# Reordered centring, variance and lower halves in the feed-forward stage, and the first expert combine split between the last down products

## What was changed

In the feed-forward loop the centring product of chunk i-2 moves from between `up1` and `up2` to behind `up3`. The last chunk's `f_lo3` moves ahead of the residual steps of the chunk before. Behind the loop the order on TensorE becomes variance 0, variance 1, centring 2, centring 3, variances 2 and 3, and ScalarE takes the inverse roots of chunks 0 and 1 ahead of the squares of chunks 2 and 3. In the expert stage the first chunk's combine is split: experts 0 to 3 come behind the down product of expert 6, experts 4 and 5 behind that of expert 7, and 6 and 7 where the whole combine stood; each waits for its own `y_lo` in place of the last one.

```diff
--- before.py
+++ after.py
@@ -189,22 +189,22 @@
     ln_pe, ln_act, ln_dve = layernorm("D")
     for i in range(NCH + 1):
         if i < NCH:
-            pe += [("up0", i), ("up1", i)] + ([("centreD", i - 2)] if i >= 2 else []) + [("up2", i), ("up3", i)]
+            pe += [(f"up{f}", i) for f in range(NF)] + ([("centreD", i - 2)] if i >= 2 else [])
             act += [(s, i) for s in ("gelu0", "gelu1", "f_hi0", "gelu2", "f_hi1", "gelu3", "f_hi2", "f_hi3")]
             if i >= 2:
                 act.append(("sqD", i - 2))
             pool += [("f_lo0", i), ("f_lo2", i)]
-            dve += [("f_lo1", i)]
+            dve += [("f_lo1", i)] + ([("f_lo3", i)] if i == NCH - 1 else [])
         if i:
             pe += [(f"down{f}", i - 1) for f in range(NF)]
             dve += [("ffn_sum", i - 1), ("x_attn", i - 1)]
-        if i < NCH:
+        if i < NCH - 1:
             dve += [("f_lo3", i)]
-    add(pe, [("centreD", 2), ("varD", 0), ("centreD", 3), ("varD", 1), ("varD", 2), ("varD", 3)])
+    add(pe, [("varD", 0), ("varD", 1), ("centreD", 2), ("centreD", 3), ("varD", 2), ("varD", 3)])
     add(pe, one("router"), [("h_turn", t) for t in range(NT // 2)], one("prefix", "totals"), [("h_turn", t) for t in range(NT // 2, NT)], one("slot_turn"),
         [("dispatch", t) for t in range(SCALE_AT)], one("scale_turn"), [("dispatch", t) for t in range(SCALE_AT, NT)], [("e_up", 0), ("e_up", 1)])
     ln_rs = lambda i: [("lnD", i), ("rsD", i)]
-    add(act, [("sqD", 2)], ln_rs(0), [("sqD", 3)], ln_rs(1), ln_rs(2), ln_rs(3), [("h_turned", 0), ("h_turned", 1)], one("r_exp"),
+    add(act, ln_rs(0), ln_rs(1), [("sqD", 2), ("sqD", 3)], ln_rs(2), ln_rs(3), [("h_turned", 0), ("h_turned", 1)], one("r_exp"),
         [("h_turned", 2), ("h_turned", 3)], one("slot_row", "scale_row", "buf0"), [("e_relu", 1)])
     add(dve, ln_dve, one(*R_STEPS[:8]), [("h_turned_lo", 0)], one(*R_STEPS[8:]))
     for t in range(NT):
@@ -215,7 +215,7 @@
             dve.append((SCALE_STEPS[t], 0))
     add(dve, one("buf1"), [("e_relu", 0)])
     for e in range(E0):
-        pe += [("e_down", e)] + ([("e_up", e + 2)] if e + 2 < E0 else [])
+        pe += [("e_down", e)] + ([("e_up", e + 2)] if e + 2 < E0 else []) + [(f"combine{j}", 0) for j in COMBINE_AFTER.get(e, ())]
         act += [("y_hi", e)] + ([("e_relu", e + 2)] if e + 2 < E0 and e + 2 not in RELU_DVE else [])
         dve += [(f"place{(3 * e + j) % E0}", (3 * e + j) // E0) for j in range(2)] + [("y_sum", e), (f"place{(3 * e + 2) % E0}", (3 * e + 2) // E0)] + \
             ([("e_relu", e + 2)] if e + 2 in RELU_DVE else []) + [("y_lo", e)]
@@ -228,7 +228,7 @@
     ln_rs, xb_copy = (lambda i: [("lnE", i), ("rsE", i)]), (lambda i: [("xb0_copy", i), ("xb0_scaled", i), ("xb1_copy", i)])
     u, z_silu, dt = (lambda i: [("u0", i), ("u1", i)]), (lambda i: [("z0_silu", i), ("z1_silu", i)]), (lambda i: [("dt0", i), ("dt1", i)])
     raw, sp = (lambda i: [("bc_hi", i), ("dt_raw_copy", i)]), (lambda i: [("sp_0", i), ("sp_1", i)])
-    add(pe, combine(0), combine(1), [("centreE", 0)], combine(2), [("varE", 0), ("centreE", 1)], combine(3), [("varE", 1)], xb(0),
+    add(pe, [(f"combine{j}", 0) for j in range(E0 - 2, E0)], combine(1), [("centreE", 0)], combine(2), [("varE", 0), ("centreE", 1)], combine(3), [("varE", 1)], xb(0),
         [("centreE", 2), ("varE", 2)], xb(1), [("centreE", 3), ("varE", 3)], xb(2), xb(3), z(0),
         [("bc", 0), ("gate0", 0), ("bc", 1), ("gate1", 0), ("bc", 2)], dt(0), [("bc", 3)], dt(1), dt(2), dt(3))
     add(act, [("sqE", 0)], ln_rs(0), [("sqE", 1)], ln_rs(1), xb_copy(0), [("sqE", 2)], ln_rs(2), xb_copy(1), [("sqE", 3)], ln_rs(3), one("a_exp"),
@@ -306,6 +306,7 @@
 
 SCALE_AT = NT - 5
 RELU_DVE = (3, 6)
+COMBINE_AFTER = {E0 - 2: range(4), E0 - 1: range(4, E0 - 2)}
 R_STEPS = ["r_logit", "r_max", "r_hit", "r_rank", "r_best", "r_oh", "r_shift", "r_base", "r_cum", "r_pos", "r_own", "r_place", "r_slot", "r_kept"]
 SCALE_STEPS = {3: "r_sum", 4: "r_recip", 5: "r_prob", 6: "r_pmax", 7: "r_precip", 8: "r_scale"}
 G_STEPS = [["g_one", "g_score"], ["g_sel"] + [f"g_top{t}" for t in range(NT // NCH)], [f"g_taken{t}" for t in range(NT // NCH)],
@@ -698,21 +699,21 @@
 
             for i in range(NCH + 1):
                 for f in range(NF) if i < NCH else ():
-                    if f == 2 and i >= 2:
-                        centre_d(i - 2)
                     pe.wait_ge(*upto("f_x_hi", i))
                     if i:
                         pe.wait_ge(*upto(f"gelu{f}", i - 1))
                     by_parts(bank(4 + f), [f_w_parts[:, k, f * P:(f + 1) * P] for k in range(2)], [ch(f_x_parts[:, k, :], i) for k in range(2)],
                              ("f_x_lo", i)).then_inc(*done(f"up{f}", i))
+                if 2 <= i < NCH:
+                    centre_d(i - 2)
                 for f in range(NF) if i else ():
                     pe.wait_ge(*upto(f"f_hi{f}", i - 1))
                     by_parts(half(0, i - 1), [f_w_parts[:, k, F + f * P:F + (f + 1) * P] for k in range(2)], [f_parts[k][:, f, :] for k in range(2)],
                              (f"f_lo{f}", i - 1), start=(f == 0), stop=(f == NF - 1)).then_inc(*done(f"down{f}", i - 1))
+            var_d(0)
+            var_d(1)
             centre_d(2)
-            var_d(0)
             centre_d(3)
-            var_d(1)
             var_d(2)
             var_d(3)
 
@@ -756,6 +757,14 @@
                     last = mm(bank(6 + e % 2)[:, f * P:(f + 1) * P], w1B[:, e, f * P:(f + 1) * P], BUF[:, e * CAP:(e + 1) * CAP], start=True, stop=True)
                 last.then_inc(*done("e_up", e))
 
+            def combine(i, experts=range(E0)):
+                for e in experts:
+                    pe.wait_ge(*upto(f"place{e}", i))
+                    pe.wait_ge(*upto("y_lo", e))
+                    for part in range(2):
+                        last = mm(half(0, i), YB[:, part, e, :], place_of(i)[:, e, :], start=(e == 0 and part == 0), stop=(e == E0 - 1 and part == 1))
+                    last.then_inc(*done(f"combine{e}", i))
+
             pe.wait_ge(*upto("h_turned_lo", NCH - 1))
             e_up(0)
             e_up(1)
@@ -771,14 +780,7 @@
                 last.then_inc(*done("e_down", e))
                 if e + 2 < E0:
                     e_up(e + 2)
-            pe.wait_ge(*upto("y_lo", E0 - 1))
-
-            def combine(i):
-                for e in range(E0):
-                    pe.wait_ge(*upto(f"place{e}", i))
-                    for part in range(2):
-                        last = mm(half(0, i), YB[:, part, e, :], place_of(i)[:, e, :], start=(e == 0 and part == 0), stop=(e == E0 - 1 and part == 1))
-                    last.then_inc(*done(f"combine{e}", i))
+                combine(0, COMBINE_AFTER.get(e, ()))
 
             def centre_e(i):
                 pe.wait_ge(*upto("x_moe", i))
@@ -802,7 +804,7 @@
             def z(i):
                 in_proj("z", DI * P, i, ("u0", "u1"))
 
-            combine(0)
+            combine(0, range(E0 - 2, E0))
             combine(1)
             centre_e(0)
             combine(2)
@@ -1108,10 +1110,11 @@
                 if i >= 2:
                     square_of("sqD", half(0, i - 2), TB, ["centreD"], i - 2)
             nc.scalar.preload_act_table_set("natural_log_exp_and_others")
+            rsqrt_of("D", 1, TB, col("eps5"), ["varD"], 0)
+            rsqrt_of("D", 1, TB, col("eps5"), ["varD"], 1)
             square_of("sqD", half(0, 2), TB, ["centreD"], 2)
-            rsqrt_of("D", 1, TB, col("eps5"), ["varD"], 0)
             square_of("sqD", half(0, 3), TB, ["centreD"], 3)
-            for i in range(1, NCH):
+            for i in range(2, NCH):
                 rsqrt_of("D", 1, TB, col("eps5"), ["varD"], i)
 
             def h_turned(q):
@@ -1443,12 +1446,14 @@
             for i in range(NCH + 1):
                 if i < NCH:
                     f_lo(1, i)
+                if i == NCH - 1:
+                    f_lo(3, i)
                 if i:
                     dve.wait_ge(*upto("down3", i - 1))
                     tt(ch(HLN, i - 1), half(0, i - 1), ch(HLN, i - 1), ALU.add).then_inc(*done("ffn_sum", i - 1))
                     dve.wait_ge(*upto("ffn_sum", i - 1))
                     stt(ch(X, i - 1), ch(HLN, i - 1), modcol(0, GA), ch(X, i - 1), ALU.mult, ALU.add).then_inc(*done("x_attn", i - 1))
-                if i < NCH:
+                if i < NCH - 1:
                     f_lo(3, i)
 
 
```

## The program it belongs to

```python
        x = x + o @ Wo
        h2 = rms_norm(x, ln2_w)
        x = x + jax.nn.gelu(h2 @ ffn_w1, approximate=False) @ ffn_w2      # 128 -> 512 -> 128
...
    x = x + ga * _L0_attn_ref(h, ...)
    h = _layernorm(x, axis=-1) * (1 + cb) + sb
    x = x + gb * _L0_ffn_ref(h, ...)
...
        # _L0_ffn_ref: 8 experts, each token to its best one, capacity 128 per expert
        slot = jnp.where(keep, routes * capacity + pos, E * capacity)
        buf = jnp.zeros((E * capacity + 1, D), x.dtype).at[slot].set(x)
        buf_e = buf[:E * capacity].reshape(E, capacity, D)
        h = jax.nn.relu(jnp.einsum('ecd,edh->ech', buf_e, w1) + b1[:, None, :])
        y = jnp.einsum('ech,ehd->ecd', h, w2) + b2[:, None, :]
        y_flat = jnp.concatenate([y.reshape(E * capacity, D), jnp.zeros((1, D), x.dtype)], axis=0)
        out = jnp.where(keep[:, None], y_flat[slot], x)
```

## Where the time went without the edit

| what | value |
|---|---|
| time, median of 3 runs | 714.84 us (712.29 to 715.96) |
| the profiled execution | 713.7 us, span 711.8 us |
| mean granted TensorE clock over the span | 0.91 |
| granted clock from 164 to 183 us (feed-forward) | 1.00 |
| granted clock from 216 to 236.3 us (experts) | 1.00 |
| granted clock from 236.3 to 245 us (first two combines) | 0.82 |
| busy over the span: PE, DVE, ACT, POOL | 81%, 81%, 53%, 57% |

### Its profile

The page is one execution under the profiler, slowest core; times in us unless marked ns, Lnnn a source line. Parts: engine busy times, 40 slices in busy tenths (PEclk is TensorE's granted clock), DMA queues, the critical chain, the costliest instruction groups (busy, mean ns, idle before and its releaser), DMA issues.

```text
span 711.8 us, 6686 instructions
## 1 busy us (share of the span) xinstructions
PE 580.1 (81%) x1874; PEld 323.2 (45%) x1874; DVE 575.3 (81%) x744; ACT 380.1 (53%) x646; POOL 405.8 (57%) x344
## 2 busy tenths in 40 slices
PE   6597676578999888889878775777777997999997
PEld 3133232146668642233323232223324776778885
DVE  0765996734687769499999999999997894989795
ACT  4566110686613157866975663566564455565553
POOL 0005887343100020369899997979776653677776
PEclk9699666779899999689999998999999998999999
DMA  8000000600011000100000000000002331344340
GB/s 298 12 1 1 0 1 18 297 0 1 1 61 60 1 0 0 44 1 0 0 23 23 23 23 22 23 11 25 23 0 77 100 108 58 112 127 138 119 117 15
DMA packets 14596, 34.95 MB, mean 49 GB/s; under 512 B 1952, under 2 KB 2240, under 8 KB 14080
## 3 DMA queue, kind: packets, MB, share of 16 engines
q1 hardware_dynamic: 14560, 34.54, 14.9%
HBM read 33.33 MB, written 1.20 MB: 49 GB/s over the span
## 4 chain that ended last, share of the span: by engine, by line
PE 38%; DVE 25%; POOL 17%; issue 12%; ACT 7%; DMA 1%; POOLq 0%; DVEq 0%; SPq 0%; ACTq 0%
PE ps L940 18%; POOL arena L1728 16%; PE ps L617 5%; DVE arena L1646 4%; DVE arena L1416 3%; PE ps L891 2%; DVE arena L1623 2%; PE ps L780 2%; DVE ps L1400 2%; PE ps L747 2%; DVE ps L1575 1%; PE ps L828 1%; PE ps L843 1%; DVE place L1531 1%; PE ps L622 1%
## 5 line engine op out<-in xcount | busy, mean ns | idle before, releaser
L1728 POOL TENSOR_TENSOR arena<-arena 128x512 f32<-128x512 f32 x186 | 229.0, 1257 | 53.1 <-DVE arena L1646 37.2
L1646 DVE TENSOR_TENSOR_SCAN arena<-ps,carry,arena 128x512 f32<-128x512 f32 x128 | 156.3, 1261 | 0.3 <-ACT ps L1270 0.3
L1270 ACT ACTIVATE ps<-arena,abase 128x512 f32<-128x512 f32 x128 | 88.1, 691 | 88.2 <-DVE arena L1646 87.4
L1851 POOL TENSOR_TENSOR h_parts<-arena,h_parts 128x512 fp32r<-128x512 f32 x68 | 100.0, 1487 | 55.9 <-ACT h_parts L1304 53.2
L891 PE MATMUL ps<-arena,core 128*128 128x512 f32 x256 | 129.8, 632 | 0.0
L940 PE MATMUL ps<-x_parts,w_hi 128*128 128x512 f32 x272 | 100.7, 410 | 3.0 <-DVE arena L1646 2.5
L976 PE MATMUL ps<-bc,sel 96*128 96x512 bf16 x128 | 45.0, 411 | 53.8 <-DVE arena L1623 37.6
L1623 DVE TENSOR_TENSOR arena<-ps,arena 128x1024 f32<-128x1024 f32 x64 | 76.7, 1199 | 7.5 <-PE ps L976 7.5
L1721 DVE TENSOR_TENSOR arena<-arena 128x512 f32<-128x512 f32 x64 | 72.5, 1132 | 2.2
L891 PEld LDWEIGHTS ps<-arena,core 128*128 128x128 f32 x256 | 51.9, 203 | 41.0 <-issue 30.2
L1716 DVE TENSOR_TENSOR arena<-ps,arena 128x512 f32<-128x512 f32 x68 | 46.4, 682 | 26.4 <-PE ps L940 20.1
(11 more groups left out here) (225 smaller groups left out, 984.3 us busy)
## 6 DMA issues: line engine op xcount, KB each, us to landing
arena<-weight_rows SPq DMA_DIRECT2D x64, 256.0 KB, 3.3
arena<-in_wB SPq DMA_DIRECT2D x2, 2048.0 KB, 12.4
arena<-in_wD SPq DMA_DIRECT2D x8, 384.0 KB, 3.1
arena<-in_cstB SPq DMA_DIRECT2D x1, 1368.0 KB, 5.7
x<-in_x SPq DMA_DIRECT2D x4, 256.0 KB, 4.9
arena<-slot_rows SPq DMA_DIRECT2D x4, 256.0 KB, 3.7
arena<-scale_rows SPq DMA_DIRECT2D x4, 256.0 KB, 3.8
out_x<-x SPq DMA_DIRECT2D x4, 256.0 KB, 2.2
```

The costliest lines, as they stand in the source:

```text
L1270: A(bank(6 + c), ch(DTG[:, c, :], i), ACT.Exp, scale=ABASE[:, c * NS + n:c * NS + n + 1]).then_inc(*done(f"dec{n}_{c}", i))
L1646: nc.vector.tensor_tensor_scan(ST[:, k % ST_RING, :], bank(6 + c), DBU[:, (2 * q + c) % DBU_RING, :], CARRY[:, k:k + 1], ALU.mult, ALU.add ...
L1728: mul = lambda o, a, b: nc.gpsimd.tensor_tensor(o, a, b, ALU.mult)
L1851: nc.gpsimd.tensor_tensor(HWP[:, 1, q % 4, :], (HW if e < E1 else HH)[:, q % H_RING, :], HWP[:, 0, q % 4, :].bitcast(f32), ALU.subtract).t ...
```

## Expected

The prediction took one chain passing from engine to engine as the bound, so TensorE's idle time on it is kernel time. Feed-forward 2.5 us plus expert stage 3.6 us is 6.1, less 0.6: 709.3 us, range 705.8 to 712.4.

## On the chip

Faster: a run takes 1.0% less time than it did.

The kernel after takes 706.90 us (median of 4 runs, 701.87 to 709.14) against 713.57 us (4 runs) of the kernel before: a ratio of 0.9899 with a 95% interval of 0.9862 to 0.9935, about 1% faster. The profiled execution took 705.5 us, its span is 703.6 us instead of 711.8, with a mean granted clock of 0.92 instead of 0.91.

What follows compares the result with a forecast made beforehand.

Steps and rivals of the forecast that it cites:

- the expert stage: Term for splitting the first combine: twelve of 16 matmuls move into TensorE's idle time around the last down product; 3.6 us.
- the feed-forward stage: Term for the feed-forward loop and the normalisation behind it: TensorE's waits covered, ScalarE starting with a ready variance; 2.5 us.
- the 0.6 us taken off for later stages: Deduction from the 6.1 us sum for what stages behind the change swallow; 0.6 us.
- The last down product: Expert stage: the moved matmuls make it come about 0.6 us later, but VectorE reaches its sum only then.
- the combine's slow first half: Expert stage: the first combine runs as 16 of 32 matmuls in 5.5 us, the second half in only 3.6 us.
- a range of 3 to 4.3 us: Expert stage: how much earlier the first combine's sum starts, with everything behind it following VectorE.
- the four matmuls that remain: Expert stage: what is left of the first combine after twelve of 16 matmuls move; about 1 us.
- The two waits ahead of the centring products: Feed-forward loop: TensorE stops 1.31 and 1.24 us for VectorE's residual; moving the product behind four up products gives 2.4 us.
- the early last lower half: End of the feed-forward loop: taken ahead of two residual steps, it gives the waiting last down product back about 0.3 us.
- the new wait for the third variance: Normalisation behind the feed-forward loop: the third variance comes just behind its square, a new wait of about 0.4 us.
- ScalarE's earlier start: Normalisation: ScalarE starts with a ready variance instead of waiting 1.67 us for a centring product; its ten steps remain.
- The way to the other side: Expert stage: moved matmuls delay the last down product by their full length and the later clock falls at worse moments; 716 us.

## Review

### Why the prediction was right, and where its terms were mis-sized

The forecast was 709.3 us from 714.84, 5.5 us less; the kernel takes 706.9, inside the range of 705.8 to 712.4, and the ratio of 0.9899 (0.9862 to 0.9935) is about 7.2 us. Against the forecast the expert stage gave 0.85 us more and the feed-forward stage 0.3 us more, and the 0.6 us taken off for later stages did not show; this adds up to the 7.2 us, but the interval, 4.6 to 9.8 us, is far wider than such a sum. The main cause is the split of the first combine: alone it gave a ratio of 0.9930 (0.9906 to 0.9953), about 5.0 us. On the chain it shortens the way from the last expert's lower half to the first combine's sum from 5.57 to 1.12 us.

*The expert stage, counted at 3.6 us, is 4.45 us.* The mechanism was right: TensorE idled while VectorE and ScalarE worked off the last experts, and twelve of the 16 matmuls of the first combine fit there. The last down product comes 0.5 us later (0.6 was forecast; 231.23 us instead of 233.65 less the 2.89 us by which this part of the chain came earlier), and VectorE still takes it up at the old place. What was mis-sized is the combine's slow first half. The forecast saw that the first 16 matmuls took 5.5 us and the next 16 3.6 us, but gave a range of 3 to 4.3 us and counted near its middle, instead of asking why. The reason is the clock: after the idle time the granted clock was 0.50 for 3.0 us. With twelve extra matmuls that nobody reads put into the idle time, and all 16 left on the path, the clock stayed at 1.00 and the way took 4.08 us. So 1.5 us are clock and 2.96 us are matmuls taken off the path. The forecast's "about 1 us" for the four matmuls that remain came out (1.12 us) for another reason, and that is luck: two products of VectorE stand there, 1.29 us long, and the sum follows them without a wait.

The Trainium skill, "TensorE: Matmul & The Clock Gate", gives in its section "Terms" a penalty of about the throttled time times (1 - K/N), where K of N clock pulses pass. By that rule 3.0 us at half clock cost an estimated 1.5 us; the trace agrees, with 5.57 - 4.08 = 1.49 us.

*The feed-forward stage, counted at 2.5 us, is 2.8 us.* The two waits ahead of the centring products are gone, as forecast; with that move alone the end of the normalisation comes 2.79 us earlier, 2.4 us had been counted. The terms beside it cancel: the early last lower half gave the last down product about 0.3 us more, as forecast, and the new wait for the third variance is 0.79 us long, not 0.4; all three together gave 2.80 us. (The prices that the forecast named, 2.4 and 0.3 less 0.4, add up to 2.3 us; the other 0.2 of its 2.5 were left to ScalarE's earlier start without a price, and ScalarE still waits 1.21 us for its first variance.) At the last lower half of the expert stage 2.67 of the 2.80 us are left in the kernel after (2.89 us less the 0.22 by which its feed-forward stage began earlier).

*The 0.6 us that later stages were to swallow* are not there in the profiled pair: 470.0 us behind the first combine's sum before, 469.2 us after. The times can't show so small a term. But the forecast took for granted that a gain in one stage is passed on by the next, and in the trace of the feed-forward part alone that failed: the low clock lasted longer there (0.56 over 6.8 us), the combine's sum came 6.80 us behind the last lower half, and 1.2 of 3.1 us were lost. The time of that kernel hardly moved, with a ratio of 0.9989 (0.9966 to 1.0012). It is not a rule: with the centring products alone moved the way took 5.69 us, but there 1.15 of the 2.79 us were lost earlier, in the routing stage between the normalisation and the experts, at a granted clock of 0.57 instead of 0.70. Where TensorE's idle time ahead of the combine was filled, by the extra matmuls or by the split, all five traces have the full clock (1.00) in the combine; in the three where it was not, the clock there is 0.56 to 0.71. With the feed-forward part and the extra matmuls together the way was 4.09 us and the ratio 0.9940 (0.9907 to 0.9973); the extra matmuls without it gave 0.9960 (0.9936 to 0.9984). By their times the two parts of the change are 0.8 and 5.0 us alone and 7.2 together, with 1.6 us and more to either side of each. So the times don't show that they fit together better than alone, and the share of the feed-forward part in the whole rests on the traces.

*The way to the other side* that the forecast named, the moved matmuls holding up the last down product by their full length, did not come: 0.5 us of delay met slack. Its second half, a clock that falls at a worse moment, was seen in the trace of the feed-forward part alone; why the clock stayed low for longer there is open.

### What to carry to other kernels

Work moved into TensorE's idle time paid twice here: what left the path (2.96 us), and the low clock that followed the idle time (1.5 us). Compare the first and the second half of a burst of equal matmuls, and read the granted clock there, before sizing the term. An accumulation over several producers need not wait for the last one: put each term behind its own producer, where the engine idles, and check that what it delays has slack. Look then for what sets the time next: here it is two products on VectorE. A gain in one stage can be lost to a low clock in the next: measure parts alone and together before dropping one that seems to do nothing.

### What the runs showed of the hardware that was not expected

A stretch in which the kernels don't differ took between 40.9 and 45.8 us, in step with the granted clock. The stretch runs from the last combine's sum to the first scan of the next layer; the tables give busy times and granted clock. The kernel before:

```profile
core 0: us, PE busy (x) PEld busy (x) DVE busy (x) ACT busy (x) POOL busy (x), PEclk, DMA share, GB/s
259.30:302.10 42.80, 35.38 (x68) 12.31 (x69) 31.71 (x46) 33.50 (x56) 8.31 (x7) 0.87 0.05 18
```

The kernel with only the centring move:

```profile
core 0: us, PE busy (x) PEld busy (x) DVE busy (x) ACT busy (x) POOL busy (x), PEclk, DMA share, GB/s
256.70:302.50 45.80, 38.37 (x68) 13.28 (x69) 32.66 (x46) 33.85 (x56) 9.24 (x7) 0.81 0.05 17
```

The kernel before with the extra matmuls (the second of its two profiled executions):

```profile
core 0: us, PE busy (x) PEld busy (x) DVE busy (x) ACT busy (x) POOL busy (x), PEclk, DMA share, GB/s
258.10:299.50 41.40, 33.99 (x68) 11.96 (x69) 30.61 (x46) 33.26 (x56) 9.77 (x7) 0.90 0.06 19
```

The feed-forward part with the extra matmuls:

```profile
core 0: us, PE busy (x) PEld busy (x) DVE busy (x) ACT busy (x) POOL busy (x), PEclk, DMA share, GB/s
255.20:296.10 40.90, 33.40 (x69) 11.81 (x69) 30.68 (x46) 33.19 (x56) 9.77 (x7) 0.91 0.06 19
```

At 0.87 it takes 42.8 us, at 0.81 45.8, at 0.90 41.4 and at 0.91 40.9; in the kernel after it is 42.5 us at 0.87. That is where the kernel with only the centring move, 713.6 us in its one run, lost the lead that it still had: its last combine's sum starts 2.6 us earlier than in the kernel before (256.73 against 259.29 us), its first scan 0.4 us later (302.49 against 302.09). These are single executions. Why the clock falls for longer in one of them than in another wasn't settled: the instructions there are the same and only the time at which they start differs.
